# Paired token tiles in the first self attention's projections, and one copy of the stacks in the second layer's self attention

**Profiler page.** One profiled execution on the slowest core, in us unless ns is written; L12 is line 12 of the kernel. 1 busy time (PEld: TensorE's weight loads), 2 busy tenths in 40 slices (PEclk: granted clock), 3 DMA queues, 4 the chain that ended last, 5 costly groups with the idle time before them and its releaser, 6 DMA issues. The chain is left out here.

```text
span 2882.2 us, 27952 instructions; the slowest of 8 cores (2838.4 to 2882.2 us)
## 1 busy us (share of the span) xinstructions
PE 2334.3 (81%) x9292; PEld 914.2 (32%) x9292; DVE 1879.8 (65%) x2726; ACT 1741.5 (60%) x2641; POOL 405.5 (14%) x397
## 2 busy tenths in 40 slices
PE   6998994799999999958799797874369886566797
PEld 3455883111111111111134343342033562112444
DVE  1385222899999999967799797976941115462414
ACT  1222331799999999979899798964831021343312
POOL 2021002301112060000010101004810110001001
PEclk9999997555555555569999999996579857786697
DMA  5013000111011110001111111111040012112100
GB/s 144 19 40 107 1 1 27 47 44 37 26 48 37 44 37 26 33 22 42 34 31 43 38 42 45 37 26 73 31 138 0 1 43 71 55 53 61 50 0 10
DMA packets 62586, 119.89 MB, mean 42 GB/s; under 512 B 10223, under 2 KB 46127, under 8 KB 56943
## 3 DMA queue, kind: packets, MB, share of 16 engines
q1 hardware_dynamic: 62443, 118.11, 13.6%
HBM read 84.04 MB, written 26.12 MB: 38 GB/s over the span
## 5 line engine op out<-in xcount | busy, mean ns | idle before, releaser
L913 PE MATMUL s1m_ps_rows<-s1m_mks,s1m_mqs 48*128 48x512 bf16 x1280 | 659.3, 618 | 112.1 <-DMA s1m_mks<-ints 48.4
L924 DVE TENSOR_REDUCE s1r_ntops<-s1m_ps_rows 128x1 f32<-128x1024 f32 x640 | 724.1, 1210 | 32.5 <-PE s1m_ps_rows L913 32.5
L930 ACT ACTIVATE s1m_ps_rows<-s1m_ps_rows,s1r_ntops 128x1024 f32<-128x1024 f32 x640 | 697.0, 1089 | 38.0 <-DVE s1r_ntops L924 38.0
L1274 ACT ACTIVATE s1a_w<-s1a_ps_keys 128x1024 f32<-128x1024 f32 x640 | 594.3, 1119 | 51.1 <-PE s1a_ps_keys L1185 46.0
L1289 DVE TENSOR_SCALAR s1a_wq<-s1a_w 128x1024 bf16<-128x1024 f32 x640 | 436.2, 707 | 102.5 <-ACT s1a_w L1274 99.8
L1185 PE MATMUL s1a_ps_keys<-s_arena 128*128 128x512 bf16 x1280 | 376.8, 387 | 32.7 <-ACT s1a_w L1274 22.5
L913 PEld LDWEIGHTS s1m_ps_rows<-s1m_mks,s1m_mqs 48*128 48x128 bf16 x1280 | 82.6, 107 | 688.1 <-ACT s1m_ps_rows L930 617.6
L2559 DVE TENSOR_REDUCE s2a_halves<-s2a_ps_m 128x1 f32<-128x512 f32 x160 | 102.8, 686 | 111.1 <-PE s2a_ps_m L2447 111.0
L1199 PE MATMUL s1a_ps_z<-s1a_wq,s1a_vs 128*32 128x512 bf16 x1280 | 128.3, 391 | 32.0 <-DVE s1a_zs L1295 17.4
L1185 PEld LDWEIGHTS s1a_ps_keys<-s_arena 128*128 128x128 bf16 x1280 | 91.6, 98 | 193.1 <-ACT s1a_w L1274 114.2
L2525 ACT ACTIVATE s2a_w<-s2a_ps_s 128x1024 f32<-128x1024 f32 x80 | 78.7, 1022 | 94.9 <-PE s2a_ps_s L2466 94.7
(11 more groups left out here) (295 smaller groups left out, 3195.9 us busy)
## 6 DMA issues: line engine op xcount, KB each, us to landing
s_arena<-ints SPq DMA_DIRECT2D x40, 384.0 KB
ints<-s1m_stage SPq DMA_DIRECT2D x12, 768.0 KB, 16.6
s1m_mqs<-ints SPq DMA_DIRECT2D x20, 384.0 KB
s1m_mks<-ints SPq DMA_DIRECT2D x20, 384.0 KB
s1x_X<-in_x_dram SPq DMA_DIRECT2D x4, 1280.0 KB, 17.8
x<-s1x_X SPq DMA_DIRECT2D x4, 1280.0 KB, 10.2
s_arena<-s1a_zs SPq DMA_DIRECT2D x80, 64.0 KB, 2.7
exps<-k1s_e SPq DMA_DIRECT2D x8, 640.0 KB, 3.0
```

The costliest lines, as they stand in the source:

```text
L913: last = nc.tensor.matmul(ps[:, m % 4, c * 512:(c + 1) * 512], qs[n % 2][:, h, t * P:(t + 1) * P], ks[n % 2][:, h, c * 512:(c + 1) * 512], ...
L924: dve.tensor_reduce(ntops[:, m:m + 1], ps[:, m % 4, :], AX_X, ALU.max, negate=True).then_inc(topped, 1)
L930: act.activation(ps[:, m % 4, :], ps[:, m % 4, :], ACT.Exp, bias=ntops[:, m:m + 1], accum_out=sums[:, m:m + 1]).then_inc(exped, 1)
L1274: act.activation(w[:, n % 4, :], ps_s[:, n % SB, :], ACT.Exp).then_inc(exped, 1)
```

**Old kernel.**

- median of 3 runs: 2880.41 us (2879.67 to 3016.01)
- the profiled execution: 2884.01 us; span of its slowest core 2882.2 us
- stage `s1q`, first to last product: 268.9 to 467.4 us
- granted clock in 320 to 468 us: 1.00, TensorE busy throughout
- `s1q` groups of ScalarE, mean ns: 128x128 affine 468 (x96), 128x640 copy 703 (x32), 128x320 copy 432 (x32)
- stage `s2a`, first load issued, first maxima, first scores, last scores: 2374.4, 2398.3, 2434.0, 2620.4 us
- granted clock 2434 to 2480, 2480 to 2530, 2530 to 2580 us: 0.81, 0.80, 0.77, with TensorE busy 33.42, 29.60, 29.61 us
- `s2a` reduction of VectorE, exponential of ScalarE, mean ns: 686 (x160), 1022 (x80)
- what the DMA engines moved in 2375 to 2434 us: 71, then 68 GB/s

**Task.**

```python
# layer 1: q, k and v are rounded to 8 bits with one step for the whole tensor
h = layer_norm(x, ln1_g, ln1_b)
q, k, v = fq_sym(h @ Wq), fq_sym(h @ Wk), fq_sym(h @ Wv)      # fq_sym needs max|.| over all tokens
w = fq_zero(softmax(q @ k.T * 16 ** -0.5))
x = x + (w @ v) @ Wo + bo
...
# layer 2: the same without rounding
h = layer_norm(x, n1_g, n1_b)
a = softmax((h @ q1) @ (h @ k1).T * 16 ** -0.5)
x = x + (a @ (h @ v1)) @ o1_w + o1_b
```

**Modification.** In `project_qkv` two tiles are taken at a time. The q and k products have 256 columns instead of 128, v is one product of 320 columns per tile instead of two of 160, and each of the 7 outputs of a pair has a bank of a ring of six, copied and counted on its own. The products of a pair come in two halves of 4 and 3 outputs: first all the 128-row parts, then the transposes of one tile of the next pair, then the 64-row parts. VectorE's maxima are taken over a pair. In `attend_float` each group has one stack of q and one of k in a ring of four, used by the maxima (rows 0 to 95) and by the scores; the maxima's rows have a semaphore of their own. Four groups are loaded at the start, and the fifth after group 0 is used up and stored. The output weights are loaded ahead of the first placing of `crows`. Four of the eight tiles' v products are issued ahead of the first maxima.

```diff
+QKV_TILES = 2
+QKV_GROUPS = NT // QKV_TILES
 def project_qkv(nc, st, weights, qk, vall, absmax, x_dram):
+    G, W = QKV_TILES, QKV_TILES * P
+    RING = 6
+    OUTS = QKC + G
+    HALVES = [range(0, 4), range(4, OUTS)]
     wqk, wv, gain, shift = weights.wqk, weights.wv, weights.gain, weights.shift
-    xn, xT = st.sb("xn", [P, 2, DP]), st.sb("xT", [P, 2, 3, P])
-    ps_t, ps = st.ps("ps_t", [P, 2, 512]), st.ps("ps", [P, 2, 1024])
+    xn, xT = st.sb("xn", [P, G, DP]), st.sb("xT", [P, 2, 3, W])
+    ps_t, ps = st.ps("ps_t", [P, 2, 512]), st.ps("ps", [P, RING, 512])
     normed, turned, made, projected, copied, x_stored = (st.sem(n) for n in (
...
-            def largest(n, k, j):
-                dve.wait_ge(copied, n + 1)
-                dve.tensor_reduce(absmax[:, 0:QKC, n:n + 1], qk[:, :, n * P:(n + 1) * P], AX_X, ALU.max,
+            def largest(s):
+                dve.wait_ge(copied, OUTS * (s + 1))
+                dve.tensor_reduce(absmax[:, 0:QKC, s:s + 1], qk[:, :, s * W:(s + 1) * W], AX_X, ALU.max,
                                   apply_absolute_value=True)
-                dve.tensor_reduce(absmax[:, QKC, n:n + 1], vall[:, n // TB, :, n % TB, :], AX_XY, ALU.max,
+                b, t = divmod(s * G, TB)
+                dve.tensor_reduce(absmax[:, QKC, s:s + 1], vall[:, b, :, t:t + G, :], mybir.AxisListType.XYZ, ALU.max,
                                   apply_absolute_value=True)
-            pipeline(NT, [(normalise, 0), (largest, 2)])
+            for s in range(QKV_GROUPS + 1):
+                for i in range(G):
+                    if s < QKV_GROUPS:
+                        normalise(G * s + i)
+                if s >= 2:
+                    largest(s - 2)
+            largest(QKV_GROUPS - 1)
...
-            def qk_sum(j, m):
-                return (ps[:, j, m * P:(m + 1) * P], lambda r, c: wqk[r, c, m * P:(m + 1) * P], lambda r, c: xT[r, j, c, :])
-            def v_sum(j, a):
-                cols = slice(a * D // 2, (a + 1) * D // 2)
-                return (ps[:, j, QK + a * D // 2:QK + (a + 1) * D // 2], lambda r, c: xT[r, j, c, :], lambda r, c: wv[r, c, cols])
-            def products(n, k, j):
-                pe.wait_ge(made, n + 1)
-                if n >= 2:
-                    pe.wait_ge(copied, n - 1)
-                for a in range(4):
-                    sums = [qk_sum(j, a)] + ([qk_sum(j, 4)] if a == 0 else [v_sum(j, a - 1)] if a < 3 else [])
-                    for out, left, right in sums:
+            def operands(s, k):
+                bank = ps[:, (OUTS * s + k) % RING, :]
+                if k < QKC:
+                    return bank[:, 0:W], lambda r, c: wqk[r, c, k * P:(k + 1) * P], lambda r, c: xT[r, s % 2, c, :]
+                i = k - QKC
+                return bank[:, 0:D], lambda r, c: xT[r, s % 2, c, i * P:(i + 1) * P], lambda r, c: wv[r, c, :]
+            def products(s):
+                pe.wait_ge(made, G * (s + 1))
+                for h, outs in enumerate(HALVES):
+                    for k in outs:
+                        o = OUTS * s + k
+                        if o >= RING:
+                            pe.wait_ge(copied, o - RING + 1)
+                        out, left, right = operands(s, k)
                         for c in range(2):
                             nc.tensor.matmul(out, left(slice(0, P), c), right(slice(0, P), c), start=c == 0, stop=False)
-                    for i, (out, left, right) in enumerate(sums):
-                        r = slice(64 * i, 64 * i + 64)
-                        last = nc.tensor.matmul(out, left(r, 2), right(r, 2), start=False, stop=True)
-                last.then_inc(projected, 1)
+                    if s + 1 < QKV_GROUPS:
+                        turn(G * (s + 1) + h)
+                    for i, k in enumerate(outs):
+                        out, left, right = operands(s, k)
+                        r = slice(64 * (i % 2), 64 * (i % 2) + 64)
+                        nc.tensor.matmul(out, left(r, 2), right(r, 2), start=False, stop=True).then_inc(projected, 1)
             pe.wait_ge(weights.loaded, weights.total)
-            pipeline(NT, [(turn, 0), (products, 1)])
+            for i in range(G):
+                turn(i)
+            for s in range(QKV_GROUPS):
+                products(s)
...
+            def copy(s, k):
+                o = OUTS * s + k
+                act.wait_ge(projected, o + 1)
+                if k < QKC:
+                    act.activation(qk[:, k, s * W:(s + 1) * W], ps[:, o % RING, 0:W], ACT.Copy).then_inc(copied, 1)
+                else:
+                    b, t = divmod(s * G + k - QKC, TB)
+                    act.activation(vall[:, b, :, t, :], ps[:, o % RING, 0:D].rearrange("p (h d) -> p h d", h=H),
+                                   ACT.Copy).then_inc(copied, 1)
+            for i in range(G):
+                affine(i)
+            for s in range(QKV_GROUPS):
+                for h, outs in enumerate(HALVES):
+                    if s + 1 < QKV_GROUPS:
+                        affine(G * (s + 1) + h)
+                    for k in outs:
+                        copy(s, k)
...
-    q1 = [st.sb(f"q1{j}", [nr, GH, W], BF16) for j in range(2)]
-    k1 = [st.sb(f"k1{j}", [nr, GH, S], BF16) for j in range(2)]
-    q2 = [st.sb(f"q2{j}", [rows, GH, W], BF16) for j in range(2)]
-    k2 = [st.sb(f"k2{j}", [rows, GH, S], BF16) for j in range(2)]
+    NB = 4
+    qs = [st.sb(f"qs{j}", [rows, GH, W], BF16) for j in range(NB)]
+    ks = [st.sb(f"ks{j}", [rows, GH, S], BF16) for j in range(NB)]
...
-    per_load1 = 16 * 2 * len(qparts)
-    per_load2 = per_load1 + 16
+    per_load = 16 * 2 * len(qparts)
+    VALUES_FIRST = 4
...
-            def load1(g):
-                if g >= 2:
-                    sp.wait_ge(h_scored, NM * (g - 1))
-                load_parts(q1[g % 2], k1[g % 2], g, loaded1[g % 2])
-            def load2(g):
-                if g >= 2:
-                    sp.wait_ge(used, U * (g - 1))
-                load_parts(q2[g % 2], k2[g % 2], g, loaded2[g % 2])
+            def load(g):
+                if g >= NB:
+                    sp.wait_ge(used, U * (g - NB + 1))
+                load_parts(qs[g % NB], ks[g % NB], g, loaded[g % NB])
             def place_rows(g):
                 sp.wait_ge(c_copied, g + 1)
-                sp.dma_start(q2[g % 2][nr:rows, :, :].rearrange("c h (t q) -> c (h t) q", q=P),
-                             crows[:, g % 2, :]).then_inc(loaded2[g % 2], 16)
+                sp.dma_start(qs[g % NB][nr:rows, :, :].rearrange("c h (t q) -> c (h t) q", q=P),
+                             crows[:, g % 2, :]).then_inc(placed[g % 2], 16)
...
-            load1(0)
-            load1(1)
-            sp.wait_ge(pads, 2)
-            load2(0)
+            for g in range(NB):
+                load(g)
+            weights.load(sp)
             place_rows(0)
-            weights.load(sp)
             for g in range(NG):
-                if g + 2 < NG:
-                    load1(g + 2)
                 if g + 1 < NG:
-                    load2(g + 1)
                     place_rows(g + 1)
                 store(g)
+                if g + NB < NG:
+                    load(g + NB)
...
-                    pe.wait_ge(loaded1[g % 2], per_load1 * (g // 2 + 1))
+                    pe.wait_ge(loaded[g % NB], per_load * (g // NB + 1))
...
-                nc.tensor.matmul(ps_m[:, m % 2, :], q1[g % 2][:, h, t * P:(t + 1) * P],
-                                 k1[g % 2][:, h, half * 512:(half + 1) * 512], start=True, stop=True).then_inc(h_scored, 1)
+                nc.tensor.matmul(ps_m[:, m % 2, :], qs[g % NB][0:nr, h, t * P:(t + 1) * P],
+                                 ks[g % NB][0:nr, h, half * 512:(half + 1) * 512], start=True, stop=True).then_inc(h_scored, 1)
...
-                    pe.wait_ge(loaded2[g % 2], per_load2 * (g // 2 + 1))
+                    pe.wait_ge(placed[g % 2], 16 * (g // 2 + 1))
...
+            for v in range(3 * VALUES_FIRST):
+                token_values(*divmod(v, 3))
             for n, (g, m) in enumerate(early_maxima()):
                 half_scores(g, m)
-                if n % 2:
-                    token_values(*divmod(n // 2, 3))
+                if n % 2 and VALUES_FIRST + n // 6 < TB:
+                    token_values(VALUES_FIRST + n // 6, n // 2 % 3)
...
-                if t == FIRST_TURN // 6 - 1:
-                    copy_tops(0)
+            copy_tops(0)
```

More of the change, by code:

```diff
@@ L692, in _, with normalise, turn @@
         def _(dve):
-            def normalise(n, k, j):
-                if n >= 2:
-                    dve.wait_ge(turned, n - 1)
-                for dst, src in ((xn[:, j, 0:D], nc.X[:, n, :]), (xn[:, j, D:DP], nc.X[:, n, 2 * P:D])):
+            def normalise(n):
+                if n >= G:
+                    dve.wait_ge(turned, n - G + 1)
+                for dst, src in ((xn[:, n % G, 0:D], nc.X[:, n, :]), (xn[:, n % G, D:DP], nc.X[:, n, 2 * P:D])):
```

(54 more changed lines are left out.)

**After the run.** Change in run time: -2.8%.

| | before | after |
|---|---|---|
| median | 2882.18 us | 2806.41 us (2800.16 to 2807.12, 4 runs) |
| ratio | | 0.9719, 95% interval 0.9666 to 0.9771 |
| span of the slowest core | 2882.2 us | 2804.4 us |

The ratio is taken against the kernel before on the same chip and leaves disturbed runs out; the medians do not. It makes 81 us less, the spans of the two traces 78 us less.

A forecast was written before the change was run, and what follows sets the result against it. The prediction took TensorE as the bound in the projections, and TensorE waiting on late-queued loads in the second self attention. Its terms: 2880 - 31 - 42 = 2807 us, range 2775 to 2842 us.

The forecast's parts named there:

- 31 us forecast: First self attention's projections: a pair of tiles takes 10.5 us against 12.4, over 16 pairs 31 us less.
- put at 0.4 us: Projections: each turn into 64-row products and back costs 0.2 us each way; a pair has two instead of eight.
- The term that was mis-sized: Projections: 0.6 us added per pair for the transposes and for waiting on ScalarE's affines across the seam.
- the 9.1 us that the forecast had for columns: Projections: a pair of tiles keeps its columns, 9.1 us of TensorE time.
- The strongest way to the other side: Projections: denser products get the clock halved, 168 us become about 250; kernel ends near 2895 us; no own chance given.
- 42 us forecast: Second self attention: net gain of 42 us from waits removed, later first scores and a higher granted clock.
- the 48 us of waits that were to go: Second self attention: TensorE's waits from late-queued loads, 37.8 us on stacks and 10.7 us on placed rows, go.
- 16 us later: Second self attention: four loads queued before the first placed rows make the first scores start about 16 us later.
- the clock's term: Second self attention: TensorE with fewer gaps is granted more than 0.8 of its clock, 10 us back.

**Why the prediction was right.**

**The main causes.** The kernel ended 78 us sooner in the trace (81 us by the ratio), and two independent causes carry it. In the projections of the first self attention TensorE passes two times instead of eight per two tiles from 128-row to 64-row products and back, at 0.41 us each time: 6 x 0.41 x 16 = 39 us, which is the 39.6 us that the stage lost. In the second self attention no stack is issued too late any more: the waits for the stacks of three groups, 37.8 us, are gone. With the ring cut from four stacks to three and nothing else changed, two of them came back with 15.5 and 14.2 us.

**The projections: 31 us forecast, 39.6 us measured (198.9 to 159.3 us).** The mechanism was right, and so was its price. A turn into 64-row products and back was put at 0.4 us and costs 0.41: the 64-row phase lasts 0.20 us more than its columns, the products behind it 0.11 us, and what stands ahead of it 0.10 us (the same four 128-column products took 0.55 us ahead of other products and 0.65 us straight ahead of a 64-row phase). With four turns per two tiles and q and k still at 128 columns the stage took 175.2 us, and with four turns per pair at 256 columns 180.4 us.

The term that was mis-sized is the one set against the gain: 0.6 us per pair, 10 us in all, for the transposes and for the wait for ScalarE's affines across the seam from one pair to the next. The transposes are no new cost, as they are part of a tile's 6.2 us before too (0.39 us there, 0.42 us now), and the wait at the seam was 0.04 us. The pair takes 9.96 us: its products' columns at 0.84 ns make 8.4 us, those of the six transposes 0.65, two turns 0.82, which is 9.9. The first two together are close to the 9.1 us that the forecast had for columns, so the 0.6 us came on top of transposes that were already in. (The 31 us was written as 16 x 1.9, which is 30.) What hides the seam is that the last phase of a pair has three outputs in it. With the outputs in four phases the last has one, TensorE waited 0.5 us more per pair at the seam, and that is 8 us of the stage's 180.4. The width of the products, for which the forecast had no term, is worth some 2 us: sixteen 128-column instructions took 0.06 us more than their columns and the turn ahead of them.

By the Trainium skill, "TensorEngine Tiling (Array Packing)", section Key Properties, changing the tiling mode drains TensorE, while changing the tile within a mode does not. The trace agrees with it: the extra time stands around each change between 128 and 64 rows, and sixteen 256-column instructions in a row take 3.56 us, their columns and the 0.11 us behind the change, with nothing between the outputs.

**The clock in the projections.** The strongest way to the other side was that denser products have the clock halved. It stayed at 1.00 from 320 to 429 us, with TensorE busy 108.1 of the 109 us. (By the terms given for it that case makes 2890 us rather than 2895.)

**The second self attention: 42 us forecast, 37.1 us measured from the first maxima to the last scores (222.1 to 185.0 us).** Its terms, one by one: of the 48 us of waits that were to go, 44 went (48.5 to 4.5 us after the first scores; one wait for placed rows stayed). The first scores were to start 16 us later and started 17.1 us later, since four groups' stacks, and behind them the output weights, which the forecast didn't count, stand in the queue ahead of the first placed rows. The clock was to give back 10 us: it rose from 0.81 to 0.93 over the main stretch, and TensorE's busy time fell by 9.9 us. So the sum held because its parts did, each within 4 us. The closeness of the clock's term is partly luck: with the stage as it was before and only the projections changed TensorE was busy 121.6 us at 0.83 instead of 126.0, and with only the second self attention changed 113.4 us at 0.95 instead of 116.1. How the clock falls is shown in a wait of the kernel before: 0.50 in ten us in which TensorE stood still for a stack, and 0.54 in the next ten, in which it worked for 7.2 us.

**What the late start cost.** With the placed rows issued behind three loads instead of four and the output weights, the scores started 36.6 us after the maxima instead of 52.8, the stage took 165.6 us instead of 185.0 and the kernel stood at 0.967 of the time before instead of 0.972 (their intervals overlap; the stage shows it plainly). By the Trainium skill, "DMA: Bandwidth & Descriptors", section Queues, rings and completion order, each DMA engine takes the descriptors of a ring in their order. That agrees: 12 KB took 15.3 us from issue to use behind the fourth load and the weights and 8.2 us without them. The other 9 us were lost before the issue: the rows were ready some 28 us after the first maxima in both kernels, and the queue, still busy with issuing what stood ahead of them, came to them 9.4 us later in the one and at once in the other. How much of it the weights cost and how much the fourth load stays open.

**The sum.** 2807 us was forecast and 2806.41 us measured. Part of that closeness is luck: the projections gave 9 us more than forecast and the second self attention 5 us less, and the stretches around them, which had no term, moved by 1 to 3 us each way. The stretch between the two stages alone, which no run changed but for the place of v's products at its end, took 1876 to 1889 us in eight traces, so a hit within 1 us can't be more than chance.

**What to carry to other kernels.**

Where products that use a part of the array's rows alternate with full ones, count the changes and not only the columns: gather the partial products of several outputs into one phase, and leave enough of them in the phase behind the transposes to hide what the next operand needs. For streamed operands compare the time at which a load is issued with the time at which its first reader comes: if the lead is shorter than one load (some 17 us from one group's issue to the next here), halving the bytes doesn't help, a deeper ring does. Small transfers on the critical path go into the queue ahead of bulk loads that are needed later.

**What the runs showed of the hardware.**

- One change from 128-row to 64-row f32 products and back costs TensorE 0.41 us: 0.10 us ahead of the 64-row phase, 0.20 us in it, with four instructions as with eight, and 0.11 us behind it. It is the same with 128 and with 256 columns, and at a granted clock of 1.00.
- One queue's loads of the k and q stacks moved about 70 GB/s with the DMA engines busy 21% (before and after alike), and the wait for the late stacks of groups 3 and 4, 1.15 MB each, was the same 14 to 16 us with every stack loaded twice and with every stack loaded once.
- TensorE's granted clock was 0.81 where it was busy 126 of 186 us, and 0.93 where it was busy 116 of 132 us, for the same instructions: taking waits away gave another 9.9 us beside the waits themselves (8.2 us between the two runs with one part of the change each).
- The clock stood at 0.50 in ten us of waiting, and at 0.54 in the ten us behind, with TensorE busy for 7.2 of them.
